# New load plan, order of steps and place of the second normalisation in a fused embedding, retention and int8 kernel

## The chip, the cores and the metric

The kernel runs on the 8 cores of one Trainium2 chip. Each core works on one row of 1024 token ids; no core talks to another. The metric is the device time of the slowest core in microseconds, median of several runs.

## What is computed

For each token `h` is a row of 256 numbers: 128 from a token table and 128 from a category table. Then come an attention-like block on the normalised rows and an int8 product on the rows normalised again:

```python
h = concat(token_table[x], category_table[x])             # 8 x 1024 x 256, fp32
h = h + attn(layernorm(h))
h = h + ffn(layernorm(h))
# attn: Q, K, V of 8 heads of 32; Q and K turned and scaled by position
scores = (Q @ K.T) * gamma_h ** (s - t) for s >= t, else 0
Y  = scores @ V                                           # then each head's row is normalised
z  = silu(X @ W_G) * (Yn * gn_weight + gn_bias)
attn = z @ W_O
# ffn
lhs_scale = max(absmax(row), 1e-12) / 127;  rhs_scale = the same per column
ffn = (round(lhs / lhs_scale) @ round(rhs / rhs_scale)) * lhs_scale * rhs_scale
```

## The kernel before

The 1024 tokens of a core are 8 tiles of 128. Each engine runs a stream of named steps, each with a tile number; the streams are written out by hand in `ORDER` (L55 to L127), and every step waits on counting semaphores of the steps it needs and of the buffers it frees. There is no loop over tiles outside these lists, so a step queued behind a waiting one waits too.

**Setup and loads.** SyncE (L339) issues the ids, the value weights, the query and key weights in two parts and the identity matrix. Then it waits for the rows of tile 0 (L346) and issues nine more: the cosine and sine tables (256 KB each, every value of half a head standing twice), `wg`, and five on the one semaphore `loaded_late` (`rhs`, `turn`, `causal`, `head_mean`, `gn`), and `wo`. GpSimd fetches the rows of each tile with an indirect DMA (`gather`, L376). VectorE subtracts each head's mean from the value weights before its list starts (L616 to L622). For fp32 accuracy each operand is split into a high part (ScalarE, `high_weights` L1036, `split_high` L911) and a low rest (VectorE `split_weights` L624, `split_low` L476; GpSimd `split_late` L388), and each product is three.

**Tile t, first half.** VectorE `stats1`, `aggregate1` (L460, L465), ScalarE `log_var1`, `rstd1` (L965, L970: the root as exp of a logarithm), VectorE `normalise1` (L469) gives `xhat`; TensorE `transpose_x` (L673), `project_qk`, `project_qk_rest`, `project_v` (L683 to L715). VectorE `rotate` (L482) multiplies with the two tables and GpSimd `add_rotated` adds. ScalarE's `copy_v` (L921) and `copy_qk` (L925), TensorE's `update`, `advance`, `scores`, `retain_first` and `retain_second` (L749 to L816) give the head outputs with a state that goes from tile to tile. `retain` of tile 0 also waits for the fetched `rhs` (L798). `gate_product` (L717) and five steps behind it give the gate; `variance`, `log_variance`, `y_rstd`, `scale_y`, `weigh_y`, `gate_y`, `output_high`, `output_low`, `output` lead to `residual` (L542), `h2`.

**Tile t, second half.** VectorE `stats2`, `aggregate2` (L547, L552); ScalarE `log_var2`, `rstd2` (L976, L981); VectorE `normalise2` (L556), `row_maximum` (L562), `row_scale` (L568), `row_inverse` (L573), `quantise` (L577, rounding by adding a large constant); TensorE `transpose_q` (L847), ScalarE `copy_q` (L1013), TensorE `ffn` (L865), VectorE `dequantise` (L584), GpSimd `add_result` (L432; VectorE for tile 7), and the store.

```python
def normalise2(t):
    dve.wait_ge(rstd2_done, t + 1)
    free_of(dve, q_done, t, RING)
    nc.vector.tensor_scalar(x2[:, t % RING, :], h2[:, t, :], mv2[:, t, 0:1], rstd2_sb[:, t:t + 1],
                            ALU.subtract, ALU.mult).then_inc(x2_done, 1)
```

The right operand `rhs` is rounded once in one step, `quantise_rhs` (L593), returned through TensorE (`return_rhs` L873) and fetched by ScalarE (`fetch_rhs` L1025). TensorE starts with 14 products of zeros (`warm_up`, L886, two records each), and has 14 more in its list; `keep_warm` (L891) is the same at the end.

## Time and profile before

| | |
|---|---|
| median of 3 runs | 97.57 us (97.46 to 97.8) |
| span of the profiled execution, slowest core (6) | 96.1 us |
| time of the profiled execution beside its span | not stated by the page |
| spans of all cores | 94.6 (core 4) to 96.1 us |
| mean granted TensorE clock | 1.000 on core 4, 0.982 on core 6 |
| busy on core 6 | TensorE 85%, VectorE 77%, ScalarE 64%, GpSimd 53% |
| loads and gathers | 4.0 MB and 1.05 MB on two queues |

The profile shows one execution on the slowest core. "Busy" is time in which an instruction of the engine ran; TensorE's instructions overlap, and most of its products appear as two records. The granted clock is a share of full speed: 1.00 is the upper level, 0.50 the lower. VectorE, ScalarE and GpSimd run their streams in order, so "idle before" names what an instruction waited for. Numbers like L473 are lines of the kernel before.

### The profile page before, as it was taken

What the parts mean: (1) busy time and instruction counts of PE and PEld (TensorE: products, weight loads), DVE (VectorE), ACT (ScalarE), POOL (GpSimd) and SP (SyncE); (2) the same over time, 40 slices, a digit from 0 to 9 for tenths busy, and PEclk for the clock granted to TensorE, in tenths of its full rate; (3) what the DMA queues carried; (4) which work ended last, traced back from release to release, by engine and by line L of the source; (5) the groups of instructions that cost most, each with busy time, mean ns of one, the idle gap of its engine ahead of it and who ended that gap; (6) DMA issues with size and microseconds to landing.
All of it is one profiled execution on the core that took longest, in us unless ns stands there. A gap on an engine that the chain in (4) does not pass through costs nothing.

```text
span 96.1 us, 2520 instructions; the slowest of 8 cores (94.6 to 96.1 us)
## 1 busy us (share of the span) xinstructions
PE 81.9 (85%) x882; PEld 65.3 (68%) x882; DVE 74.5 (77%) x192; ACT 61.4 (64%) x184; POOL 51.3 (53%) x63
## 2 busy tenths in 40 slices
PE   5965989989697999999999997999699999396760
PEld 5955969857555857778777875987397778265540
DVE  4078549499998299886977579998957998999960
ACT  5017032994785967698989894697879976832410
POOL 0695003939439991966952418724492975433060
PEclk9997599999999999999999999999999999999999
DMA  0793987121201121000100000000011110100113
GB/s 2 136 276 65 224 265 207 22 60 27 62 7 34 44 65 27 18 16 0 55 0 14 21 0 19 8 0 7 0 61 26 63 58 7 55 0 0 55 55 109
DMA packets 5484, 5.21 MB, mean 54 GB/s; under 512 B 1248, under 2 KB 4576, under 8 KB 5472
## 3 DMA queue, kind: packets, MB, share of 16 engines
q1 hardware_dynamic: 5088, 4.01, 16.0%
q0 software_dynamic: 384, 1.05, 4.2%
q8 instruction: 7, 0.11, 0.6%
q14 instruction: 5, 0.04, 0.2%
HBM read 3.48 MB, written 1.05 MB: 47 GB/s over the span
## 4 chain that ended last, share of the span: by engine, by line
PE 40%; DVE 26%; DMA 13%; issue 7%; ACT 6%; SPq 3%; POOLq 1%; POOL 1%; DVEq 0%; ACTq 0%
DMA h<-in_table,ids_sb 6%; DMA gn_sb<-in_gn 5%; DVE xhat L473 5%; PE bank_y L804 4%; PE bank_qk L692 4%; PE bank_s L786 4%; PE bank_g L729 4%; PE bank_v L713 3%; PE bank_o L838 3%; PE bank_qkt L746 3%; DVE rot_sin L487 3%; PE bank_y L808 2%; PE bank_g L770 2%; DVE g_den L516 2%; DVE rot_cos L486 2%
## 5 line engine op out<-in xcount | busy, mean ns | idle before, releaser
L406 POOL TENSOR_TENSOR qk_rot<-rot_cos,rot_sin 128x512 f32<-128x512 f32 x8 | 10.3, 1284 | 15.9 <-DVE rot_sin L487 15.8
L889 PE MATMUL bank_qkt<-zeros 128*128 128x128 f32 x56 | 10.5, 364 | 3.2 <-DMA ident<-in_ident 2.0
L889 PEld LDWEIGHTS bank_qkt<-zeros 128*128 128x128 f32 x56 | 10.0, 276 | 3.4 <-DMA ident<-in_ident 2.2
L934 ACT COPY qbd<-bank_qkt 32x256 f32<-32x256 f32 x32 | 11.5, 360 | 0.5 <-PE bank_qkt L746 0.2
L786 PE MATMUL bank_s<-qbd,kT 128*32 128x512 f32 (+3 forms) x128 | 10.2, 438 | 0.0
L380 POOL DMA_INDIRECT h<-in_table,ids_sb x8 | 8.3, 1040 | 3.5 <-DMA ids_sb<-in_ids 2.3
L398 POOL TENSOR_TENSOR y_lo<-y,y_hi 128x256 fp32r<-128x256 f32 x8 | 6.1, 761 | 7.4 <-ACT y_hi L993 7.4
L473 DVE TENSOR_SCALAR xhat<-h,mv,rstd_sb 128x256 f32<-128x256 f32 x8 | 7.1, 884 | 2.0 <-ACT rstd_sb L973 2.0
L435 POOL TENSOR_TENSOR res<-deq,h 128x256 f32<-128x256 f32 x7 | 5.2, 743 | 5.8 <-DVE deq L590 5.7
L423 POOL TENSOR_TENSOR zT<-yn,gates 128x256 f32<-128x256 f32 x7 | 5.2, 748 | 4.8 <-DVE yn L538 3.9
L486 DVE TENSOR_TENSOR rot_cos<-bank_qk,cos_sb 128x512 f32<-128x512 f32 x8 | 5.4, 674 | 3.1 <-PE bank_qk L698 3.1
L786 PEld LDWEIGHTS bank_s<-qbd,kT 128*32 128x32 f32 x128 | 4.9, 109 | 4.1 <-issue 2.0
L412 POOL TENSOR_SCALAR_AFFINE_SELECT sT<-sT 128x512 f32<-128x512 f32 x8 | 5.1, 643 | 3.4 <-ACT sT L945 3.3
L698 PE MATMUL bank_qk<-w_hi,xT_lo 128*128 128x512 f32 x16 | 5.4, 421 | 0.9 <-DVE xT_lo L479 0.9
L516 DVE TENSOR_SCALAR g_den<-g_exp 128x256 f32<-128x256 f32 x8 | 4.6, 571 | 1.5 <-ACT g_exp L951 1.5
L429 POOL TENSOR_TENSOR zT_lo<-zT,zT_hi 128x256 fp32r<-128x256 f32 x7 | 5.5, 780 | 0.5 <-ACT zT_hi L1011 0.5
L808 PE MATMUL bank_y<-qbd,state 128*32 128x128 f32 x112 | 5.7, 273 | 0.0
L692 PE MATMUL bank_qk<-w_hi,xT_hi 128*128 128x512 f32 x16 | 5.3, 411 | 0.3 <-ACT xT_hi L919 0.3
L487 DVE TENSOR_TENSOR rot_sin<-bank_qk,sin_sb 128x512 f32<-128x512 f32 x8 | 5.4, 676 | 0.0
L496 DVE TENSOR_TENSOR sT<-bank_s,causal 128x512 f32<-128x512 f32 x8 | 5.4, 674 | 0.0
L838 PE MATMUL bank_o<-wo_hi,zT_hi 128*128 128x256 f32 x16 | 3.8, 318 | 1.8 <-ACT zT_hi L1011 1.6
L919 ACT CAST xT_hi<-bank_v 128x256 fp32r<-128x256 f32 x6 | 2.2, 369 | 4.7 <-PE bank_v L680 3.7
(137 smaller groups left out, 245.4 us busy)
## 6 DMA issues: line engine op xcount, KB each, us to landing
out<-res SPq DMA_DIRECT2D x8, 128.0 KB, 1.9
w_sb<-in_w_qkv SPq DMA_DIRECT2D x3, 256.0 KB
v_turned<-v_sb SPq DMA_DIRECT2D x32, 16.0 KB, 1.8
cos_sb<-in_cos_t SPq DMA_DIRECT2D x1, 256.0 KB, 2.9
sin_sb<-in_sin_t SPq DMA_DIRECT2D x1, 256.0 KB, 5.1
wg_sb<-in_w_g SPq DMA_DIRECT2D x1, 256.0 KB, 5.7
rhs_sb<-in_rhs SPq DMA_DIRECT2D x1, 256.0 KB, 5.3
wo_sb<-in_w_o SPq DMA_DIRECT2D x1, 256.0 KB, 5.2
```

Source lines behind the costliest of these rows:

```text
L380: pool.indirect_dma_start(h0[:, t, :], None, table, bass.IndirectOffsetOnAxis(ap=ids_sb[:, t:t + 1], axis=0))\
L406: nc.gpsimd.tensor_tensor(qk_rot[:, t % QK_RING, :], rot_cos[:, t % RING, :], rot_sin[:, t % RING, :], ALU.add).then_inc(rot_added, 1)
L473: nc.vector.tensor_scalar(xhat[:, t % RING, :], h0[:, t, :], mv1[:, t, 0:1], rstd1_sb[:, t:t + 1], ALU.subtract, ALU.mult).then_inc(xhat_d ...
L486: nc.vector.tensor_tensor(rot_cos[:, t % RING, :], bank_qk[:, :], cos_sb[:, :], ALU.mult)
L487: nc.vector.tensor_tensor(pairs(rot_sin[:, t % RING, :]), swapped(bank_qk[:, :]), pairs(sin_sb[:, :]), ALU.mult).then_inc(rotated, 1)
L516: nc.vector.tensor_scalar(g_den[:, u % RING, :], g_exp[:, u % RING, :], EXP_MAX, 1.0, ALU.min, ALU.add)\
L692: pe.matmul(bank_qk[:, :], xT_hi[:, r, k, :], w[:, k, W_CUTS[0]], start=(n + k == 0), stop=False)
L786: ins = pe.matmul(ps_s[g][rows:rows + BLK, :, first:], kT[:, t % QK_RING, g, first:first + BLK], qbd[:, t % QK_RING, g, :, first:], start= ...
L808: ins = pe.matmul(ps_y[h * HD:h * HD + HD, g * P:g * P + P], state[:, t, g, :], qbd[:, t % QK_RING, g, h, :], start=False, stop=True)
L838: pe.matmul(ps_out, zT_hi[:, r, k, :], w[:, k, :], start=(n + k == 0), stop=False)
L889: pe.matmul(ps_qkt[:, 0, :], zeros[:, :], zeros[:, :], start=True, stop=True)
L934: nc.scalar.copy(qbd[rows, t % QK_RING, :, h, :], ps_qkt[rows, 0:HG, :])
```

## The change

What it does:

- Loads: ScalarE issues the query and key weights at its start; SyncE issues the rest without waiting for tile 0, in another order and with one semaphore each. The cosine and sine tables are half as long: the cosines are read twice, the sines are copied out with both signs by ScalarE (`sign_sin`). The identity and the matrix of head means are made on GpSimd (`make_identity`, `make_blocks`), and the gathers 0 to 6 stand one behind another.
- Setup: the centring of the value weights is three steps inside the lists, the middle one on ScalarE (`sum_wv`, `average_wv`, `centre_wv`); the rounding of `rhs` is `rhs_maximum`, `rhs_scales` (two), `rhs_inverse` and `quantise_rhs` (two), and its scales come back in a step of their own (`return_scale`, `fetch_scale`).
- Second normalisation: `normalise2` on VectorE is gone. ScalarE's `centre2` writes mean minus `h2`. Maximum and rounding work on that; since the deviation cancels in the rounded values it enters only `result_scale`, a 128 x 1 product, with the signs and the lower bound of the maximum set to match.
- TensorE has 18 products of zeros before its list and none in it; `keep_warm` stays at 12. All five lists are in a new order.

```diff
+AMAX_MIN = 1e-12 * EPS ** 0.5
...
-WARM_UP = 14
+WARM_UP = 18
...
-        warm_up 0  warm_up 1  warm_up 2  warm_up 3  warm_up 4  warm_up 5  warm_up 6  warm_up 7  transpose_x 0  warm_up 8
-        project_qk 0  project_qk_rest 0  project_v 0  transpose_x 1  warm_up 9  warm_up 10  warm_up 11  warm_up 12
-        warm_up 13  project_qk 1  project_qk_rest 1  transpose_qk 0  update 0  project_v 1  transpose_x 2  advance 0
...
+        transpose_x 0  project_qk 0  project_qk_rest 0  project_v 0  transpose_x 1  project_qk 1  update 0
+        transpose_qk 0  advance 0  project_qk_rest 1  transpose_x 2  gate_product 0  project_v 1  gate_rest 0
+        scores 0  project_v 2  transpose_qk 1  project_qk 2  project_qk_rest 2  transpose_x 3  gate_product 1
...
+        output_rest 5  keep_warm 3  keep_warm 4  keep_warm 5  keep_warm 6  keep_warm 7  output 6  keep_warm 8
+        output_rest 6  transpose_q 4  output 7  output_rest 7  ffn 4  keep_warm 9  keep_warm 10  transpose_q 5
+        transpose_q 6  ffn 5  ffn 6  transpose_q 7  keep_warm 11  ffn 7""",
...
-        stats1 0  aggregate1 0  split_weights 0  normalise1 0  split_weights 1  split_low 0  stats1 1  aggregate1 1
-        normalise1 1  rotate 0  split_low 1  stats1 2  aggregate1 2  normalise1 2  sum_state 0  rotate 1  quantise_rhs 0
...
+        sum_wv 0  split_weights 0  stats1 0  aggregate1 0  centre_wv 0  normalise1 0  stats1 1  aggregate1 1
+        split_weights 1  split_low 0  stats1 2  aggregate1 2  normalise1 1  rotate 0  rhs_maximum 0  stats1 3
+        split_low 1  normalise1 2  sum_state 0  rhs_scales 0  rotate 1  split_low 2  gate_denominator 0
...
+        weigh_y 6  result_scale 3  aggregate2 4  gate_denominator 7  dequantise 3  row_maximum 4  gate 7
+        row_scale 4  residual 5  result_scale 4  scale_y 7  stats2 5  weigh_y 7  row_inverse 4  gate_y 7
+        aggregate2 5  quantise 4  residual 6  output_low 7  stats2 6  aggregate2 6  row_maximum 5  residual 7
+        row_maximum 6  stats2 7  row_scale 5  row_scale 6  aggregate2 7  row_inverse 5  row_inverse 6  quantise 5
+        quantise 6  row_maximum 7  row_scale 7  result_scale 5  row_inverse 7  dequantise 4  quantise 7
+        dequantise 5  result_scale 6  dequantise 6  result_scale 7  dequantise 7  add_result 7""",
...
-        round_mean 0  high_weights 2  copy_v 0  log_var1 2  rstd1 2  copy_qk 0  high_weights 3  split_high 2
...
+        high_weights 0  average_wv 0  log_var1 0  rstd1 0  high_weights 1  split_high 0  sign_sin 0  log_var1 1
+        rstd1 1  log_var1 2  copy_v 0  rstd1 2  split_high 1  high_weights 2  copy_state 0  copy_qk 0  split_high 2
...
+        log_var1 4  copy_scores 0  copy_qk 1  gate_exp 1  split_high 3  log_var1 5  round_mean 0  square_y 0
...
+        gate_sigmoid 6  log_var2 3  square_y 7  copy_q 3  rstd2 3  gate_exp 7  centre2 4  log_var2 4  gate_log 7
+        gate_sigmoid 7  rstd2 4  log_variance 7  y_rstd 7  output_high 6  output_high 7  centre2 5  log_var2 5
+        copy_q 4  centre2 6  centre2 7  log_var2 6  rstd2 5  rstd2 6  copy_q 5  copy_q 6  log_var2 7  rstd2 7
+        copy_q 7""",
...
-        gather 0  gather 1  clear_q 0  clear_q 1  gather 2  add_rotated 0  gather 3  split_late 0  add_rotated 1
...
+        make_identity 0  clear_q 0  gather 0  gather 1  gather 2  gather 3  gather 4  gather 5  gather 6
+        add_rotated 0  split_late 0  clear_q 1  make_blocks 0  add_rotated 1  clear_q 2  mask_scores 0  clear_q 3
...
             sp.dma_start(w_sb[:, :, W_CUTS[1]], w_qkv[:, :, W_CUTS[1]]).then_inc(loaded_v, 16)
-            for cut in (slice(0, D), slice(D, 2 * D)):
-                sp.dma_start(w_sb[:, :, cut], w_qkv[:, :, cut]).then_inc(loaded_qk, 16)
-            sp.dma_start(ident[:, :], ident_d).then_inc(loaded_ident, 16)
-            sp.wait_ge(gathered[0], 16)
-            sp.dma_start(cos_sb[:, :], cos_t).then_inc(loaded_tab, 16)
-            sp.dma_start(sin_sb[:, :], sin_t).then_inc(loaded_tab, 16)
+            sp.dma_start(cos_sb[:, :, :], cos_t).then_inc(loaded_cos, 16)
+            sp.dma_start(sin_half[:, :, :], sin_t).then_inc(loaded_sin, 16)
             sp.dma_start(wg_sb[:, :, :], w_g).then_inc(loaded_g, 16)
-            for dst, src in ((rhs_sb[:, :, :], rhs), (turn_sb[:, :, :], turn), (causal[:, :], causal_d),
-                             (head_mean[:, :], mean_d), (gn_sb[:, :], gn)):
-                sp.dma_start(dst, src).then_inc(loaded_late, 16)
+            sp.dma_start(turn_sb[:, :, :], turn).then_inc(loaded_turn, 16)
+            sp.dma_start(causal[:, :], causal_d).then_inc(loaded_causal, 16)
+            sp.dma_start(rhs_sb[:, :, :], rhs).then_inc(loaded_rhs, 16)
+            sp.dma_start(gn_sb[:, :], gn).then_inc(loaded_gn, 16)
             sp.dma_start(wo_sb[:, :, :], w_o).then_inc(loaded_o, 16)
...
+            def make_identity(_):
+                nc.gpsimd.memset(head_mean[:, :], 1.0 / HD).then_inc(blank, 1)
+                nc.gpsimd.memset(ident[:, :], 0.0).then_inc(blank, 1)
+                pool.wait_ge(blank, 2)
+                nc.gpsimd.affine_select(out=ident[:, :], in_=ident[:, :], compare_op=ALU.not_equal, fill=1.0, base=0,
+                                        pattern=[[1, P]], channel_multiplier=-1).then_inc(ident_ready, 1)
...
-                nc.vector.tensor_tensor(rot_cos[:, t % RING, :], bank_qk[:, :], cos_sb[:, :], ALU.mult)
+                nc.vector.tensor_tensor(pairs(rot_cos[:, t % RING, :]), pairs(bank_qk[:, :]),
+                                        cos_sb[:, :, :].unsqueeze(2).to_broadcast([P, 2 * HEADS, 2, HD // 2]), ALU.mult)
...
-            def normalise2(t):
-                dve.wait_ge(rstd2_done, t + 1)
-                free_of(dve, q_done, t, RING)
-                nc.vector.tensor_scalar(x2[:, t % RING, :], h2[:, t, :], mv2[:, t, 0:1], rstd2_sb[:, t:t + 1],
-                                        ALU.subtract, ALU.mult).then_inc(x2_done, 1)
...
             def row_scale(t):
                 dve.wait_ge(amax_done, t + 1)
-                nc.vector.tensor_scalar(x2_scale[:, t:t + 1], amax[:, t:t + 1], 1e-12, 1.0 / QMAX,
+                nc.vector.tensor_scalar(x2_scale[:, t:t + 1], amax[:, t:t + 1], AMAX_MIN, -1.0 / QMAX,
                                         ALU.max, ALU.mult).then_inc(scale_done, 1)
+            def result_scale(t):
+                dve.wait_ge(scale_done, t + 1)
+                dve.wait_ge(rstd2_done, t + 1)
+                nc.vector.tensor_scalar(deq_scale[:, t:t + 1], x2_scale[:, t:t + 1], rstd2_sb[:, t:t + 1], -1.0,
+                                        ALU.mult, ALU.mult).then_inc(deq_scale_done, 1)
...
-                    dve.wait_ge(rhs_fetched, 1)
+                    dve.wait_ge(rhs_fetched, 2)
+                dve.wait_ge(deq_scale_done, t + 1)
                 free_of(dve, res_done, t, RING)
-                nc.vector.scalar_tensor_tensor(deq[:, t % RING, :], ps_acc[t], x2_scale[:, t:t + 1], rhs_scale[:, :],
+                nc.vector.scalar_tensor_tensor(deq[:, t % RING, :], ps_acc[t], deq_scale[:, t:t + 1], rhs_scale[:, :],
                                                ALU.mult, ALU.mult).then_inc(deq_done, 1)
...
-            def quantise_rhs(_):
-                dve.wait_ge(loaded_late, 16 * LATE_LOADS)
-                prepared(nc.vector.tensor_reduce(rq_amax[:, :], rhs_sb[:, :, :], AX.X, ALU.max,
-                                                 apply_absolute_value=True))
-                prepared(nc.vector.tensor_scalar(rq_scale[:, :], rq_amax[:, :], 1e-12, 1.0 / QMAX, ALU.max, ALU.mult))
-                marks["rhs_scale"] = n[0]
-                prepared(nc.vector.reciprocal(rq_inv[:, :], rq_scale[:, :]))
-                for m in range(KC):
-                    ins = nc.vector.tensor_scalar(rq_t[:, m, :], rhs_sb[:, m, :],
-                                                  rq_inv[:, m:m + 1], ROUND, ALU.mult, ALU.add)
-                ins.then_inc(rhs_quantised, 1)
+            def rhs_maximum(_):
+                dve.wait_ge(loaded_rhs, 16)
+                nc.vector.tensor_reduce(rq_amax[:, :], rhs_sb[:, :, :], AX.X, ALU.max, apply_absolute_value=True)\
+                  .then_inc(rhs_amax_done, 1)
+            def rhs_scales(m):
+                dve.wait_ge(rhs_amax_done, 1)
+                nc.vector.tensor_scalar(rq_scale[:, m:m + 1], rq_amax[:, m:m + 1], 1e-12, 1.0 / QMAX, ALU.max,
+                                        ALU.mult).then_inc(rhs_scale_done, 1)
...
+            def rhs_inverse(_):
+                dve.wait_ge(rhs_scale_done, KC)
+                nc.vector.reciprocal(rq_inv[:, :], rq_scale[:, :]).then_inc(rhs_inv_done, 1)
...
+            def quantise_rhs(m):
+                dve.wait_ge(rhs_inv_done, 1)
+                nc.vector.tensor_scalar(rq_t[:, m, :], rhs_sb[:, m, :], rq_inv[:, m:m + 1], ROUND, ALU.mult, ALU.add)\
+                  .then_inc(rhs_quantised, 1)
...
+            def sum_wv(_):
+                dve.wait_ge(loaded_v, 16)
+                nc.vector.tensor_reduce(wv_sum[:, :, :], wv, AX.X, ALU.add).then_inc(wv_summed, 1)
...
+            def centre_wv(_):
+                dve.wait_ge(wv_averaged, 1)
+                nc.vector.tensor_tensor(wv, wv, wv_mean[:, :, :].unsqueeze(3).to_broadcast([P, KC, HEADS, HD]),
+                                        ALU.subtract).then_inc(wv_centred, 1)
...
-            dve.wait_ge(loaded_v, 16)
-            wv = w_sb[:, :, W_CUTS[1]].rearrange("p c (h d) -> p c h d", d=HD)
-            prepared(nc.vector.tensor_reduce(wv_mean[:, :, :], wv, AX.X, ALU.add))
-            prepared(nc.vector.tensor_scalar(wv_mean[:, :, :], wv_mean[:, :, :], 1.0 / HD, None, ALU.mult))
-            prepared(nc.vector.tensor_tensor(wv, wv, wv_mean[:, :, :].unsqueeze(3).to_broadcast([P, KC, HEADS, HD]),
-                                             ALU.subtract))
...
-                    pe.wait_ge(rhs_fetched, 1)
+                    pe.wait_ge(lo_done, 2)
+                pe.wait_ge(v_copied, t + 1)
...
-                pe.wait_ge(rhs_quantised, 1)
-                pe.wait_ge(rhs_rows_done, 1)
+                pe.wait_ge(rhs_quantised, KC)
...
+                        ins = pe.transpose(rhs_t[:, c, m, :], rq_t[:, m, c * P:c * P + P], ident[:, :])
+                ins.then_inc(rhs_back, 1)
+            def return_scale(_):
+                pe.wait_ge(rhs_rows_done, 1)
+                pe.wait_ge(rhs_fetched, 1)
                 for m in range(KC):
-                    ins = pe.transpose(ps_var[:, m * P:m * P + P], rq_row[:, m, :], ident[:, :])
+                    ins = pe.transpose(bank_o[:, 1, m * P:m * P + P], rq_row[:, m, :], ident[:, :])
                 ins.then_inc(rhs_back, 1)
...
-            pe.wait_ge(loaded_ident, 16)
...
+            def centre2(t):
+                act.wait_ge(mv2_done, t + 1)
+                free_of(act, q_done, t, RING)
+                nc.scalar.activation(x2[:, t % RING, :], h2[:, t, :], ACT.Identity, bias=mv2[:, t, 0:1], scale=-1.0)\
+                  .then_inc(x2_done, 1)
...
-                                     rhs_t.rearrange("p m c n -> p (m c n)"), ACT.Copy, bias=-ROUND)
-                nc.scalar.copy(rhs_scale[:, :], ps_var).then_inc(rhs_fetched, 1)
+                                     rhs_t.rearrange("p m c n -> p (m c n)"), ACT.Copy, bias=-ROUND)\
+                  .then_inc(rhs_fetched, 1)
...
+            def average_wv(_):
+                act.wait_ge(wv_summed, 1)
+                nc.scalar.activation(wv_mean[:, :, :], wv_sum[:, :, :], ACT.Copy, scale=1.0 / HD)\
+                  .then_inc(wv_averaged, 1)
...
+            def sign_sin(_):
+                act.wait_ge(loaded_sin, 16)
+                signed = sin_sb[:, :].rearrange("p (h s e) -> p h s e", s=2, e=HD // 2)
+                nc.scalar.activation(signed[:, :, 0, :], sin_half[:, :, :], ACT.Copy, scale=-1.0)\
+                  .then_inc(signed_sin, 1)
+                nc.scalar.copy(signed[:, :, 1, :], sin_half[:, :, :]).then_inc(signed_sin, 1)
...
-                act.wait_ge(loaded_late, 16 * LATE_LOADS)
+                act.wait_ge(blocks_ready, 1)
...
-                        act.wait_ge(setup_dve, marks["centred"])
+                        act.wait_ge(wv_centred, 1)
...
+            for cut in (slice(0, D), slice(D, 2 * D)):
+                act.dma_start(w_sb[:, :, cut], w_qkv[:, :, cut]).then_inc(loaded_qk, 16)
...
-        cos_t[:, m, :, 0, :] = cos_t[:, m, :, 1, :] = amp * np.cos(ang)[:, None, :]
-        sin_t[:, m, :, 1, :] = amp * np.sin(ang)[:, None, :]
-        sin_t[:, m, :, 0, :] = -sin_t[:, m, :, 1, :]
+        cos_t[:, m] = amp * np.cos(ang)[:, None, :]
+        sin_t[:, m] = amp * np.sin(ang)[:, None, :]
```

## Rows read from the trace of the kernel before

**Rows 1.** The page: span of the slowest core, and of all.

```profile
span 96.1 us, 2520 instructions; the slowest of 8 cores (94.6 to 96.1 us)
```

**Rows 2.** Stretches of core 6: us, then busy us (x instructions) per engine, clock, DMA.

```profile
11.90:29.50 17.60, 15.15 (x137) 11.79 (x135) 14.61 (x28) 10.75 (x33) 8.72 (x9) 1.00 0.33 91
29.50:80.60 51.10, 49.16 (x645) 38.09 (x645) 41.79 (x113) 41.62 (x129) 31.83 (x40) 1.00 0.09 25
80.60:93.60 13.00, 8.91 (x61) 6.83 (x60) 11.75 (x41) 5.73 (x17) 5.24 (x7) 1.00 0.09 32
```

**Rows 3.** TensorE groups of core 6, 11.8 to 29.5 us: zeros (busy us, mean ns).

```profile
L889 PE MATMUL bank_qkt<-zeros 128*128 128x128 f32 x14 | 2.2, 286 | 0.0
```

**Rows 4.** Chain of waits in order of time: start us, us, what.

```profile
2.82 5.33 DMA h<-in_table,ids_sb
...
11.39 5.25 DMA gn_sb<-in_gn
...
18.22 1.62 DVE xhat L473
...
23.06 1.69 DVE rq_t L603
```

**Rows 5.** Stretches of core 6, columns as in rows 2.

```profile
4.00:5.00 1.00, 1.00 (x7) 1.00 (x6) 0.00 (x0) 0.00 (x0) 0.76 (x1) 1.00 1.00 346
...
8.00:12.00 4.00, 3.62 (x18) 3.63 (x19) 2.64 (x5) 0.99 (x3) 0.63 (x1) 0.57 0.73 143
```

**Rows 6.** Timeline of TensorE, core 6: start us, us, what [idle before].

```profile
1.13 5.20 PE L889 MATMUL bank_qkt<-zeros 128*128 128x128 f32 x28 [1.13 <-DVE zeros L607]
8.38 3.66 PE L889 MATMUL bank_qkt<-zeros 128*128 128x128 f32 x16 [2.05 <-DMA ident<-in_ident]
11.88 0.38 PE L680 MATMUL bank_v<-ident,xhat 128*128 128x128 f32 x2
...
29.49 0.44 PE L680 MATMUL bank_v<-ident,xhat 128*128 128x128 f32 x2 [0.82 <-DVE xhat L473]
```

**Rows 7.** The same on core 4.

```profile
8.14 2.05 PE L889 MATMUL bank_qkt<-zeros 128*128 128x128 f32 x16 [0.83 <-DMA ident<-in_ident]
10.13 0.44 PE L680 MATMUL bank_v<-ident,xhat 128*128 128x128 f32 x2
```

**Rows 8.** Instructions on `w_sb`: ns min/median/max, first and last start.

```profile
L343 SPq DMA_DIRECT2D w_sb<-in_w_qkv x2: 602/608/615, 2.0 to 2.6; - x2
L1044 ACT CAST w_hi<-w_sb x2: 613/829/1045, 6.9 to 7.9; 128x1024 fp32r<-128x1024 f32 x1, 128x512 fp32r<-128x512 f32 x1
L628 DVE TENSOR_TENSOR w_lo<-w_sb,w_hi x2: 683/937/1191, 8.8 to 10.2; 128x1024 fp32r<-128x1024 f32 x1, 128x512 fp32r<-128x512 f32 x1
```

**Rows 9.** Timeline of VectorE, core 6, columns as in rows 6.

```profile
13.04 0.41 DVE L463 BATCH_NORM_STATS2 stats_sb<-h 128x6 f32<-128x256 f32 x1
...
14.27 0.41 DVE L473 TENSOR_SCALAR xhat<-h,mv,rstd_sb 128x256 f32<-128x256 f32 x1 [0.60 <-ACT rstd_sb L973]
...
81.07 0.42 DVE L516 TENSOR_SCALAR g_den<-g_exp 128x256 f32<-128x256 f32 x1 [0.32 <-ACT g_exp L951]
...
84.41 0.83 DVE L559 TENSOR_SCALAR x<-h,mv,rstd_sb 128x256 f32<-128x256 f32 x1
...
93.19 0.42 DVE L654 TENSOR_TENSOR res<-deq,h 128x256 f32<-128x256 f32 x1 [0.26 <-POOL res L435]
```

**Rows 10.** Groups of core 6: names, shapes, count, busy us, mean ns, idle before.

```profile
L380 POOL DMA_INDIRECT h<-in_table,ids_sb x8 | 8.3, 1040 | 3.5 <-DMA ids_sb<-in_ids 2.3 <-issue 0.9
...
L486 DVE TENSOR_TENSOR rot_cos<-bank_qk,cos_sb 128x512 f32<-128x512 f32 x8 | 5.4, 674 | 3.1 <-PE bank_qk L698 3.1
...
L559 DVE TENSOR_SCALAR x<-h,mv,rstd_sb 128x256 f32<-128x256 f32 x8 | 4.4, 553 | 0.4 <-ACT rstd_sb L984 0.4
...
L998 ACT ACTIVATE ln_var<-bank_y,eps_col 128x256 f32<-128x256 f32 x8 | 3.8, 470 | 0.7 <-PE bank_y L824 0.5
...
L570 DVE TENSOR_SCALAR x_scale<-amax 128x1 f32<-128x1 f32 x8 | 1.1, 142 | 0.0
```

188 lines of the change are left out of this document (103 added, 85 removed).

## The prediction

> **What bounds the kernel now.** The page comes first: the slowest core spans 96.1 us [rows 1]. Its busy shares are averages over stages, so the second view cuts the slowest core into stretches [rows 2]. From 29.5 to 80.6 us TensorE is busy 49.16 of 51.10 us: there it is the bound, and only 1.94 us are unused. From 11.9 to 29.5 it is busy 15.15 of 17.60 us, but 2.2 of these are products of zeros [rows 3], so 4.65 us are not real work. From 80.6 on VectorE is the bound, busy 11.75 of 13.00 us. So three stages count: the start, which is latency; the middle, which is TensorE; the end, which is a VectorE chain.
>
> The chain of waits [rows 4] shows what holds the start. The rows of tile 0 land at 8.15 (2.82 + 5.33); SyncE waited for them before its other nine loads, and `gn_sb`, the last of the five on one shared semaphore, lands at 16.64. ScalarE stands before `mean_r` for it, with `copy_v 0` behind. Then VectorE has 1.62 us in one `xhat` and 1.69 us in the quantising of `rhs`, ahead of `split_low 2`, for which TensorE waits.
>
> The cores span 94.6 to 96.1 us [rows 1], and the clock tells them apart. Core 6, the slowest, is granted 0.57 of the clock from 8 to 12 us [rows 5]. There TensorE had stopped at 6.33, at the upper level, and resumed at 8.38 with zeros, and 16 records took 3.66 us [rows 6]; on core 4, the fastest, they took 2.05, so that the first transpose starts at 10.13 and not at 11.88 [rows 7]. That is about the 1.5 us between the spans.
>
> The page states no time for the profiled execution besides its span. I take the 1.5 us between 96.1 and the median of the runs, 97.57, as what lies around it, and as unchanged; each term is taken off 97.57.
>
> **A. The first transpose: -0.4.** In both orders `split_weights 0` stands before `normalise1 0`, and in the new one before `stats1 0` as well, so the path runs through the query and key weights. They were issued from 2.0, and `w_hi` began at 6.9 [rows 8]. Now ScalarE issues them from its start, some 1.2 us sooner, but SyncE's loads no longer wait and seven gathers follow each other: more traffic beside them. The landing lies between 5.7 (sooner by the full 1.2) and 9.1 (rival 2); I take 7.4, near the middle. Behind it stand 1.05 for `w_hi`, 1.19 for `w_lo` [rows 8], 1.64 from the start of the statistics to the end of `xhat`, as tile 1 has it (13.04 to 14.68 [rows 9]), and 0.2 for hand-overs: 11.48, against 11.88. At the low end tile 0 itself, landing at 8.15, allows 8.15 + 1.64 + 0.2 = 10.0. The identity comes from GpSimd before its first gather, while it would wait for the indices, so nothing waits for a load of it. ScalarE's two issues delay only its table load, which lies beside its wait for weights.
>
> **B. The clock: +0.9.** Eighteen `warm_up` are 36 records instead of 28; at 5.20/28 us each [rows 6] they end at 7.8, and nothing follows until 11.48. In core 6 the clock fell to the lower level (1.2 GHz) about 2.0 us after TensorE stopped, and was back (2.4 GHz) 3.4 us later [rows 5, 6]. The same from 7.8 gives 9.8 to 13.2. Of this 1.7 us lie on real work at half speed, 0.9 us lost. Before, the slow stretch fell on zeros and is already in the 11.88. Bounds: 0, as on core 4, and rival 4.
>
> The Trainium skill (TensorE: Matmul & The Clock Gate, Part 1: The HAM clock gate) calls the throttled clock the default, which activity releases. By that rule the longer pause costs every core something on tile 0, and B would be no less than this; core 4, which paused and kept its clock, is against it here.
>
> **C. From the first transpose to the steady part: -2.1.** Of the 4.65 us, 2.2 are zeros beside `transpose_x 0` and `1`, which the new order drops. `transpose_x 1` follows `project_v 0` directly; `round_mean` moves behind `gate_exp 1` and the shared semaphore is split, so `copy_v 0` no longer stands behind `gn_sb`. The rounding of `rhs` is cut into steps with others between them, and `retain` of tile 0 no longer waits for its results. Gathers 0 to 6 take 1.04 us each on GpSimd [rows 10] and leave its stream near 3 + 7 x 1.15 = 11 us, before `add_rotated 0` is due. New waits: `sign_sin` (two copies of 256 elements, at most 0.47 each by `ln_var` [rows 10]) ahead of `rotate 0`, and `split_late 0` on GpSimd ahead of `gate_product 0`; the first fits beside `project_qk 0`, with `copy_v 0` queued behind it. Placing the new order by hand with the durations of the rows, TensorE waits 0.4 for `xT_hi 0`, 0.7 for `rotate 0`, 0.8 for `add_rotated 0` and the first state, 0.6 for `copy_qk`: 2.5 us unused instead of 4.65. Bounds: 0 and -3.6.
>
> **D. The middle: -0.9.** No TensorE work goes. Of 1.94 us unused I take half, as VectorE gets lighter. It loses eight `normalise2` (553 ns each, 4.4 us) and gets eight `result_scale`, priced as `x_scale`, 142 ns: 1.1 us [rows 10]. `normalise2` has the form of `xhat`, and that takes 0.41 alone but 1.62 in front of GpSimd's work [rows 4, 9]. ScalarE gets eight `centre2` with a column as bias, priced as `ln_var`, 470 ns [rows 10]: 3.8 us, beside 41.6 busy of 51.1 [rows 2]. The smaller cosine table, read twice, changes nothing on VectorE by the nearest row, `rot_cos` with its PSUM operand at 674 ns [rows 10]; SyncE moves 256 KB less of tables. Bounds: -1.9, and +1.0 if ScalarE's new work lands ahead of what TensorE waits for.
>
> **E. The end: -0.95.** Behind `gate_product 7` VectorE has three `normalise2`; the first takes 0.83 [rows 9], the others about the 0.41 of `xhat` alone. In slots before the next instruction that is 0.75 + 0.35 + 0.35 = 1.45. Four `result_scale` in slots of 0.12 give back 0.5. Aggregate, logarithm, root and normalise before the maximum become aggregate, centre, maximum; this is hidden, as VectorE is full there. The last `dequantise`, `add_result` and store stay. Bounds: 0 and -1.6.
>
> Sum: 97.57 - 0.4 + 0.9 - 2.1 - 0.9 - 0.95 = 94.1 us.
>
> **Rivals.**
> 1. *Tile 0 is early and the clock holds.* For it: core 4's clock, and the 10.0 that tile 0 allows. A is -1.5 and B 0: 97.57 - 1.5 - 2.1 - 0.9 - 0.95 = 92.1. Against it: the pause before tile 0 gets longer. Chance 0.25.
> 2. *The weights land late.* In a full stretch the queues moved 346 GB/s [rows 5]. If three queues get equal parts, the 512 KB of ScalarE's have landed when 1536 KB have moved, 5.1 us at 300 GB/s behind a start near 4.0: 9.1. Tile 0 starts 1.7 later than in A: 95.8. Against it: `gather 0`, alone on its queue beside 0.8 MB on SyncE's, took 5.33 us to land [rows 4]; it got no equal part. The Trainium skill (DMA: Bandwidth & Descriptors, Queues, rings and completion order) says that each DMA engine takes turns between the rows that have work; that would be this case. Chance 0.12.
> 3. *The middle gives the lead back.* ScalarE with 3.8 us more, or GpSimd behind its gathers, paces tiles 3 to 7; TensorE's 49 us do not shrink but wait more. Then A to D come to nothing: 97.57 - 0.95 = 96.6. Against it: both engines are under 82% busy in the middle [rows 2]. Chance 0.15.
> 4. *Slower: the clock stays low through tiles 0 and 1.* The slow stretch in core 6 ended beside dense zeros, which the new order hasn't; it has some 5 us of real work with gaps until its first scores. At half speed all 5 us are lost instead of B's 0.9: 98.2. It decides once the low stretch reaches past about 20 us, where the gains are used up. Chance 0.08.
>
> **Numbers.** The forecast has 0.40: 94.1. The range reaches from below rival 1 to rival 3: 91.8 to 96.8. A measurement of this kernel tells about 0.3% (0.3 us) from no change. Slower takes rival 4 and an edge of rival 3: 0.09; the same 0.02; faster 0.89.
>
> **What would show it.** Right: the first transpose of the slowest core near 11.5, a granted clock near 0.5 that reaches onto tile 0; the transpose of tile 3 near 24 instead of 29.49 [rows 6]; `gn_sb` gone from the chain; under 1.5 us unused in the middle; and the way from the last `g_den` (81.07) to the last `res` (93.19 + 0.42 [rows 9]) 11.6 instead of 12.5 us. Wrong: `xT_hi 0` after 13, a low clock after 14, VectorE waiting for `centre2` at the end, TensorE waiting for ScalarE's copies in the middle.

## The result, and the profile after

The changed kernel takes 96.91 us (median of 17 runs, 96.33 to 97.68) against 97.8 for the kernel before in the same session (17 runs): a ratio of 0.9935, 95% interval 0.9909 to 0.9961. Faster, but by 0.9 us instead of the 3.5 that were forecast, and just outside the range. The page of after:

```profile
span 95.3 us, 2514 instructions; the slowest of 8 cores (94.3 to 95.3 us)
PE 79.6 (84%) x862; PEld 63.5 (67%) x862; DVE 69.3 (73%) x192; ACT 62.7 (66%) x195; POOL 51.6 (54%) x68
PEclk9999955599999999999999999999999999999955
DMA  0999960000000000000000010200002001100023
GB/s 2 133 286 285 275 248 12 0 14 14 13 20 23 6 14 21 7 5 23 7 3 24 21 41 3 76 14 0 0 3 68 19 6 62 40 16 0 0 97 123
```

The slowest core is core 5 now. VectorE is busy 5.2 us less than before, where 3.3 were forecast, and ScalarE 1.3 more, where 3.8 were: its eight `centre2` alone take 4.1, and other work of it got less. What is new stands in the rows of the clock and of DMA, in 40 slices of 2.4 us: the DMA engines are over 90% busy without a break from 2.4 to 12 us, and TensorE's clock is low from 12 to 19 us and at the end. The chain of waits (start, us, what):

```profile
2.88 8.48 DMA h<-in_table,ids_sb
11.39 0.44 DVE stats_sb L499
12.03 0.58 DVE w_sb L660
12.63 0.42 DVE xhat L509
14.41 2.05 PE bank_qk L744 x4
17.31 1.29 PE bank_v L765 x6
```

Against [rows 4]: the rows of tile 0 take 8.48 us to land, not 5.33, and the start hangs on them, not on the weights. `gn_sb` is gone from the chain. TensorE's timeline of core 5 (start, us, what, idle before) and four stretches (length, then busy us of TensorE, its weight loads, VectorE, ScalarE, GpSimd; clock, DMA share, GB/s):

```profile
1.12 6.30 PE L948 MATMUL bank_qkt<-zeros 128*128 128x128 f32 x36 [1.12 <-DVE zeros L664]
13.19 0.66 PE L732 MATMUL bank_v<-ident,xhat 128*128 128x128 f32 x2 [5.77 <-DVE xhat L509]
14.41 1.19 PE L744 MATMUL bank_qk<-w_hi,xT_hi 128*128 128x512 f32 x2 [0.55 <-ACT xT_hi L979]
18.39 0.63 PE L732 MATMUL bank_y<-ident,xhat 128*128 128x128 f32 x2
```

```profile
12.00:14.00 2.00, 0.66 (x2) 0.29 (x2) 1.94 (x6) 1.23 (x4) 0.00 (x0) 0.55 0.77 275
16.00:18.00 2.00, 2.00 (x9) 1.72 (x8) 0.56 (x1) 0.00 (x0) 0.00 (x0) 0.50 0.00 0
18.00:20.00 2.00, 1.54 (x7) 1.09 (x7) 2.00 (x6) 1.32 (x4) 1.18 (x1) 0.74 0.00 0
28.10:80.70 52.60, 50.35 (x679) 40.23 (x679) 42.87 (x115) 44.37 (x141) 32.47 (x40) 1.00 0.07 20
```

TensorE pauses 5.77 us ahead of tile 0, and from 12 to some 19 us its clock is at the lower level: tile 0's products take twice their time, and the second tile's transpose starts 5.2 us after the first. In the steady part, from the transpose of tile 3 to the last `g_den`, 52.60 − 50.35 = 2.25 us of TensorE are unused. Groups of instructions on VectorE and ScalarE (busy us, mean ns), and the end on VectorE with two of GpSimd's rows:

```profile
L575 DVE TENSOR_SCALAR yn<-y_scaled,gn_sb 128x128 f32<-128x128 f32 x16 | 9.4, 625 | 0.1
L509 DVE TENSOR_SCALAR xhat<-h,mv,rstd_sb 128x256 f32<-128x256 f32 x8 | 3.7, 465 | 0.1
L607 DVE TENSOR_SCALAR deq_scale<-x_scale,rstd_sb 128x1 f32<-128x1 f32 x8 | 1.7, 208 | 0.1
L1051 ACT ACTIVATE x<-h,mv 128x256 f32<-128x256 f32 x8 | 4.1, 506 | 2.2 <-DVE mv L591 2.1
```

```profile
79.46 1.00 DVE L575 TENSOR_SCALAR yn<-y_scaled,gn_sb 128x128 f32<-128x128 f32 x2
80.70 0.29 DVE L553 TENSOR_SCALAR g_den<-g_exp 128x256 f32<-128x256 f32 x1
83.76 1.04 DVE L575 TENSOR_SCALAR yn<-y_scaled,gn_sb 128x128 f32<-128x128 f32 x2
92.70 0.42 DVE L703 TENSOR_TENSOR res<-deq,h 128x256 f32<-128x256 f32 x1
```

```profile
79.58 0.79 POOL L434 TENSOR_TENSOR y_lo<-y,y_hi 128x256 fp32r<-128x256 f32 x1 [0.46 <-ACT y_hi L1060]
83.99 0.73 POOL L465 TENSOR_TENSOR zT_lo<-zT,zT_hi 128x256 fp32r<-128x256 f32 x1 [0.52 <-ACT zT_hi L1078]
```

`yn`, the group norm's weight and bias, is an instruction that the change doesn't touch, and yet it takes 625 ns instead of 354, 4.4 us more on VectorE. `xhat` went the other way, from 884 ns to 465. In the kernel before (core 6) the two were

```profile
L473 DVE TENSOR_SCALAR xhat<-h,mv,rstd_sb 128x256 f32<-128x256 f32 x8 | 7.1, 884 | 2.0 <-ACT rstd_sb L973 2.0
L538 DVE TENSOR_SCALAR yn<-y_scaled,gn_sb 128x128 f32<-128x128 f32 x16 | 5.0, 354 | 0.0
```

In the middle VectorE didn't get lighter: it is busy 42.87 us there, against 41.79 before [rows 2]. `yn` stretches beside GpSimd's work: the pair at 79.46 ends at 80.46, GpSimd's `y_lo` at 80.37; the pair at 83.76 ends at 84.80, `zT_lo` at 84.72. From the last `g_den` to the end of the last `res` it is 93.12 − 80.70 = 12.42 us, against 12.54 [rows 9].

So the account for the slowest cores, 96.1 to 95.3: first transpose 11.88 to 13.19, +1.3; from it to the last `g_den` 69.19 to 67.51, −1.7; from there to the last `res` −0.1; behind it 2.5 to 2.2, −0.3. Together −0.8.

### The profile page after: what moved, and what is told of

The parts are those of the page before. It is cut to its first block, busy times and chain, and to the rows that moved or that the text cites. A ratio compares the mean times of both kernels' runs of the same rounds, so it can differ in the third digit from the quotient of the medians.

```text
span 95.3 us, 2514 instructions; the slowest of 8 cores (94.3 to 95.3 us)
## 1 busy us (share of the span) xinstructions
PE 79.6 (84%) x862; PEld 63.5 (67%) x862; DVE 69.3 (73%) x192; ACT 62.7 (66%) x195; POOL 51.6 (54%) x68
## 3 DMA queue, kind: packets, MB, share of 16 engines
q1 hardware_dynamic: 4256, 3.09, 11.2%
## 4 chain that ended last, share of the span: by engine, by line
PE 35%; DVE 22%; ACT 17%; DMA 11%; issue 10%; POOL 2%; DVEq 0%; ACTq 0%
DMA h<-in_table,ids_sb 9%; PE bank_qk L744 6%; ACT qbd L994 4%; PE bank_s L838 4%; DVE yn L575 4%; PE bank_v L765 4%; PE bank_qk L750 3%; PE bank_g L822 3%; PE bank_qkt L798 2%; DVE g_den L553 2%; DVE q_big L618 2%; DMA ids_sb<-in_ids 2%; PE bank_o L891 2%; DVE stats_sb L587 2%; PE bank_y L857 2%
## 5 line engine op out<-in xcount | busy, mean ns | idle before, releaser
L994 ACT COPY qbd<-bank_qkt 32x256 f32<-32x256 f32 x32 | 11.6, 362 | 0.3
L838 PE MATMUL bank_s<-qbd,kT 128*32 128x384 f32 (+3 forms) x128 | 10.3, 438 | 0.5 <-ACT kT L995 0.5
L575 DVE TENSOR_SCALAR yn<-y_scaled,gn_sb 128x128 f32<-128x128 f32 x16 | 9.4, 625 | 0.1
L398 POOL DMA_INDIRECT h<-in_table,ids_sb x8 | 7.8, 974 | 2.1 <-issue 1.8
L732 PE MATMUL bank_v<-ident,xhat 128*128 128x128 f32 x12 | 2.7, 306 | 6.2 <-DVE xhat L509 6.2
L948 PE MATMUL bank_qkt<-zeros 128*128 128x128 f32 x36 | 6.3, 356 | 1.1 <-DVE zeros L664 1.1
L744 PE MATMUL bank_qk<-w_hi,xT_hi 128*128 128x512 f32 x16 | 6.0, 461 | 1.0 <-ACT xT_hi L979 1.0
L948 PEld LDWEIGHTS bank_qkt<-zeros 128*128 128x128 f32 x36 | 6.1, 269 | 1.1 <-DVE zeros L664 1.1
L732 PEld LDWEIGHTS bank_v<-ident,xhat 128*128 128x128 f32 x12 | 1.4, 151 | 6.9 <-issue 5.9
L1051 ACT ACTIVATE x<-h,mv 128x256 f32<-128x256 f32 x8 | 4.1, 506 | 2.2 <-DVE mv L591 2.1
```

Source lines behind the costliest of these rows:

```text
L398: pool.indirect_dma_start(h0[:, t, :], None, table, bass.IndirectOffsetOnAxis(ap=ids_sb[:, t:t + 1], axis=0))\
L575: ins = nc.vector.tensor_scalar(yn[:, t % RING, g, :], y_scaled[:, t % RING, g, :], gn_sb[:, g:g + 1], gn_sb[:, HG + g:HG + g + 1], ALU.mu ...
L744: pe.matmul(bank_qk[:, :], xT_hi[:, r, k, :], w[:, k, W_CUTS[0]], start=(n + k == 0), stop=False)
L838: ins = pe.matmul(ps_s[g][rows:rows + BLK, :, first:], kT[:, t % QK_RING, g, first:first + BLK], qbd[:, t % QK_RING, g, :, first:], start= ...
L948: pe.matmul(ps_qkt[:, 0, :], zeros[:, :], zeros[:, :], start=True, stop=True)
L994: nc.scalar.copy(qbd[rows, t % QK_RING, :, h, :], ps_qkt[rows, 0:HG, :])
```

## The experiments

Ratios are to the kernel before, run beside each; the changed kernel's is 0.9935. "Held" means that SyncE waits for `gathered[0]`.

**What delays tile 0, and what the low clock costs.** a1_hold puts back the wait that the change dropped; it has no other edit:

```
+            sp.wait_ge(gathered[0], 16)
             sp.dma_start(cos_sb[:, :, :], cos_t).then_inc(loaded_cos, 16)
```

> The changed kernel with one wait put back: SyncE issues its third and later loads only once the rows of tile 0 have landed. Theory (the start is late because gather 0 lands at 11.4 beside 3 MB of loads): gather 0 lands near 8 again, the first transpose moves from 12.1-13.3 to about 10.3-11, the clock is still lost for some cores, and the time falls by 1.5 to 3 us, to a ratio against the kernel before of 0.965 to 0.98. Rival (the lead is lost in the middle, the start is hidden): ratio 0.99 or more, the first transpose earlier but the end unchanged. Second rival (cos, sin and wg now land too late): rotate 0 waits for a load near 14 and the gain is under 1 us.

Measured: 95.62 us, ratio 0.9793 (0.9751 to 0.9835). Core 0:

```profile
7.71 0.34 SPq L365 DMA_DIRECT2D cos_sb<-in_cos_t  x1
8.51 1.23 DVE L678 TENSOR_TENSOR w_lo<-w_sb,w_hi 128x1024 fp32r<-128x1024 f32 x1 [1.08 <-ACT w_hi L1131]
9.66 0.42 DVE L500 BATCH_NORM_STATS2 stats_sb<-h 128x6 f32<-128x256 f32 x1
```

`gather 0` has landed before 7.71, when SyncE goes on; the first transposes start at 11.2 to 11.7 on the eight cores instead of 12.1 to 13.3. The eight early loads were what delayed it. Now the weights' path of the prediction's term A is the limit: VectorE waits 1.08 us for `w_hi`, and the statistics of a tile that is there stand behind `w_lo`. Its sum for that path, 11.48, lies in the measured 11.2 to 11.7.

a2_warm has the loads as in the change, and `WARM_UP = 42` instead of 18:

> The changed kernel with 42 products of zeros ahead of the list instead of 18, which last to about 12.6 us; the loads stay as they are. Theory (half speed on tiles 0 and 1 costs about 3 us): the clock stays at the upper level, transposes 1 follows the first by about 3.2 us instead of 5.2, and the time falls by 2 to 3 us, ratio 0.965 to 0.975. Rival (the first tiles are latency of the other engines, so the clock costs nothing there): ratio 0.99 or more, at a mean granted clock of 0.98 or more.

Measured: 95.88 us, ratio 0.982 (0.9777 to 0.9863). On core 4, with the clock at 1.00 throughout the start:

```profile
13.05 0.38 PE L732 MATMUL bank_v<-ident,xhat 128*128 128x128 f32 x2
16.17 0.38 PE L732 MATMUL bank_y<-ident,xhat 128*128 128x128 f32 x2
```

The zeros end at 12.2 to 14.1 and even delay tile 0 on most cores, and still it pays: the two transposes are 3.1 us apart, not 5.2. So the low clock costs 2.1 us at the start. From the first transpose to the last `g_den` it is 65.5 or 65.6 us on six of the eight cores (65.7 and 66.9 on the others), against 67.5 in the change and 69.2 before.

a3_hold_warm has both edits (29 `warm_up`):

> Both edits, with 29 products of zeros (to about 10.2 us). Theory: the first transpose near 10.3 at the upper clock and the time 4 to 5 us under the changed kernel's, ratio 0.94 to 0.955; if both effects are one and the same microseconds, no better than the better of the two. Rival (the middle gives a lead back): the transposes of tiles 3 to 7 are earlier by less and less, and the ratio stays above 0.975.

Measured: 96.7 us, ratio 0.9881 (0.9837 to 0.9926), clearly worse than a1_hold alone, and not better than a2_warm (the two intervals overlap at the edge). Cores 4 and 5 keep their clock, but on core 1 the second transpose comes at 18.2. On core 4 VectorE waits 0.84 us for the held `rhs_sb`, with the split of tile 1 behind it, and the transpose of tile 2 follows that of tile 1 by 5.8 us instead of 4.1 in a2_warm. What holds core 1 is taken up at e3_all below.

b2_no_hold drops the same wait of SyncE from the kernel *before*:

> The kernel before with the wait for the rows of tile 0 taken out of SyncE's loads, and nothing else. Theory (the unheld loads delay gather 0): gather 0 lands at 10 to 11.5 instead of 8.2, the first transpose moves by 1 to 3 us, gn_sb lands some 3 us sooner, and the time is 0.5 us less to 1.5 us more. Rival (GpSimd's seven gathers, not SyncE's loads, delay gather 0): gather 0 still lands near 8.2 and the kernel is 1 to 2 us faster, since gn_sb is no longer waited for.

Measured: 98.35 us, ratio 1.0061 (1.0025 to 1.0096). There too the early loads cost: the statistics of tile 0 start at 8.5 to 9.6 instead of 7.7 to 8.4, less late than I expected, and the first transposes at 10.7 to 13.2 instead of 9.9 to 12.0, with the clock low in the zeros on seven cores instead of two. The way from there to the last `g_den` gets shorter, 67.7 to 68.6 us against 68.9 to 70.5, and gives back all but 0.6%.

c2_gathers keeps SyncE's loads early and instead holds gathers 2 to 6 on GpSimd until `gather 0` has landed:

> The kernel after with gathers 2 to 6 held on GpSimd until gather 0 has landed, and clear_q 1 ahead of them; SyncE's eight loads stay unheld. It tells which traffic delays gather 0. Theory that SyncE's 1.2 MB of loads do (held, they gave 9.3 to 9.9 as the start of the statistics): here gather 0 still lets the statistics start at 10.3 to 11.4 and the time stays at 96.7 to 97.0 us. Rival: the gathers behind it on its own queue do: the statistics start before 9.9, the first transpose near 11.3, 95.5 to 96.0 us. Between: both share it.

Measured: 96.89 us, ratio 0.9936 (0.9898 to 0.9974), as in the change. The first `xhat` starts at 11.4 to 12.4 (the change 11.6 to 12.7, a1_hold 10.6 to 11.1). The gathers behind it on its own queue are a small part of the delay; the loads of the other queues are most of it.

**What the centring on ScalarE is worth.** b1_centre makes that part of the change alone in the kernel before; a4_normalise takes it alone out of the kernel after.

```
-        normalise2 4  ...  dequantise 4          (VectorE, before)
+        result_scale 4  dequantise 4
-        log_var2 4  rstd2 4                      (ScalarE)
+        centre2 4  log_var2 4  rstd2 4
```

> The kernel before with one part of the change alone: ScalarE centres the residual row and VectorE makes the result's scale, in place of normalise2; loads, setup and all other orders stay. Theory (term E): VectorE's chain behind gate_product 7 loses three normalise2 and gains small result_scale, 0.6 to 1.0 us less from the last g_den to the last res (12.5 to about 11.7), TensorE's middle unchanged: 96.9 to 97.2 us against 97.8. Rival 1: the deviation's logarithm and root stand behind centre2 on ScalarE and the other VectorE work moves up only to wait for ScalarE: 97.6 to 98.0. Rival 2: ScalarE's 4 us more delay what TensorE waits for in the middle: over 98.1.

> The kernel after with normalise2 back on VectorE ahead of each maximum, no centre2 and no result_scale; logarithm and root of the deviation stand where centre2 stood. Theory that the centring is worth something at the end: three normalise2 of 0.4 to 0.8 us return to the end, its way from the last g_den to the last res grows from 12.3 to 13.0 or more, 97.6 to 98.2 us. Rival: the end of the new order has lost the gain to weigh_y beside GpSimd and to small waits, so the way stays under 12.6 and the time at 96.7 to 97.2.

Measured: b1_centre 98.46 us, ratio 1.0057 (1.0018 to 1.0096); a4_normalise 98.25 us, ratio 1.0057 (1.0024 to 1.0089). In the old order the part gives nothing: from the last `g_den` to the last `res` the cores with a full clock take 12.73 us, those of before 12.54. Three `result_scale` of 0.20 now stand among the last `dequantise`, and GpSimd's work holds another instruction instead (`zT` takes 0.99 there, 0.41 before). In the new order the same part is worth 1.2% of the time: without it core 2, with its clock low at the end, ends so

```profile
80.55 0.29 DVE L553 TENSOR_SCALAR g_den<-g_exp 128x256 f32<-128x256 f32 x1 [0.57 <-ACT g_exp L1010]
93.79 0.42 DVE L702 TENSOR_TENSOR res<-deq,h 128x256 f32<-128x256 f32 x1
```

which is 13.66 us (13.47 on the cores that keep their clock) against 12.2 to 12.4 with it. The size of term E was about right for taking three `normalise2` away (1.2 us), but it was taken off the end of the old order, 12.54 us; the new order's own end is 0.9 to 1.1 us longer.

The same two runs tell what stretches `yn`. Its group in a4_normalise, then in b1_centre:

```profile
L575 DVE TENSOR_SCALAR yn<-y_scaled,gn_sb 128x128 f32<-128x128 f32 x16 | 8.5, 570 | 0.1
L541 DVE TENSOR_SCALAR yn<-y_scaled,gn_sb 128x128 f32<-128x128 f32 x16 | 5.0, 354 | 0.0
```

The old order without `normalise2` keeps its 354 ns; the new order with `normalise2` has 570. So 3.5 of the 4.4 us come with the rest of the change, its new order first of all, in which GpSimd's steps stretch `yn` and no longer `xhat`; only 0.9 come with the centring. That 4.4 us is also what the eight `normalise2` had cost [rows 10] is chance.

**What the stretched `yn` costs.** d1_yn_form keeps two instructions, in the form with two inputs:

```
-   tensor_scalar(yn[g], y_scaled[g], gn_sb[:, g:g+1], gn_sb[:, HG+g:HG+g+1], mult, add)
+   scalar_tensor_tensor(yn[g], y_scaled[g], gn_sb[:, g:g+1], gn_sb[:, HG+g:HG+g+1].to_broadcast([P, P]), mult, add)
```

> The kernel after with weigh_y's two instructions in the form with two inputs (the bias as a broadcast tile operand, scalar_tensor_tensor) in place of tensor_scalar; the same values. Theory: the one-input form ends only when GpSimd's running operation ends, which gave 625 ns as mean and 1.04 us for the two at 83.76; the two-input form isn't held, so yn takes 250 to 330 ns each, VectorE loses some 4 us of busy time, the end gets 0.4 to 0.6 shorter (11.8 instead of 12.3), and the time is 96.2 to 96.5 us. Rival 1: yn is stretched whatever its form (port or bank shared with GpSimd): mean over 550 ns, 96.9. Rival 2: yn gets short but something else ends last: mean under 330 ns, time 96.8 to 97.0.

Measured: 97.31 us, ratio 0.9963 (0.9933 to 0.9993), `yn` 643 ns. The form isn't the point: my theory of the one-input form is refuted. d2_yn_psum makes one instruction of the two, by moving the weight into `scale_y`, which reads PSUM:

```
 scale_y:  for g: scalar_tensor_tensor(y_scaled[g], ps_y[g], gn_sb[:, g:g+1], y_rstd[g], mult, mult)
 weigh_y:  tensor_tensor(yn, y_scaled, gn_sb[:, HG:2*HG] broadcast, add)
```

> The kernel after with the group norm's weight moved into scale_y (two instructions of 128 elements that read PSUM) and only the bias left in weigh_y (one tensor_tensor of 256 elements, the bias broadcast); same values. Theory: tensor_tensor and instructions that read PSUM aren't held by GpSimd's running operation, so y_scaled takes about 0.30 x 2 and yn 0.41, together 1.0 us on VectorE wherever it stands, against 0.42 + 0.59 alone and 0.42 + 1.04 beside GpSimd: the two places at the end give 0.4 each, the end is 11.7 to 12.0 us instead of 12.3, 96.3 to 96.6 us. Rival: yn is stretched in this form too (over 0.6 us), 96.9 or more. Second rival: the end doesn't depend on it: yn short, end still 12.2 or more.

Measured: 96.0 us, ratio 0.9853 (0.9808 to 0.9897), 0.8 us less than the change. The group of `yn`, its place at the end with GpSimd's row (core 1), and the steady part:

```profile
L576 DVE TENSOR_TENSOR yn<-y_scaled,gn_sb x8: 392/412/1453, 37.0 to 83.0; 128x256 f32<-128x256 f32 x8
L567 DVE SCALAR_TENSOR_TENSOR y_scaled<-bank_y,gn_sb,y_rstd x16: 320/343/353, 36.4 to 82.4; 128x128 f32<-128x128 f32 x16
```

```profile
83.00 1.00 POOL L465 TENSOR_TENSOR zT_lo<-zT,zT_hi 128x256 fp32r<-128x256 f32 x1 [0.52 <-ACT zT_hi L1079]
83.01 0.41 DVE L576 TENSOR_TENSOR yn<-y_scaled,gn_sb 128x256 f32<-128x256 f32 x1
83.45 0.83 DVE L689 TENSOR_TENSOR zT<-yn,gates 128x256 f32<-128x256 f32 x1
```

```profile
28.30:79.90 51.60, 50.24 (x679) 40.31 (x679) 40.64 (x115) 44.44 (x142) 33.00 (x40) 1.00 0.07 21
```

`y_scaled` never takes over 353 ns; `yn`, in SBUF alone, still took 1453 once. At 83.0 it is `yn` that goes first and GpSimd's instruction that takes 1.00 instead of 0.73, and then `zT` takes 0.83. So two inputs don't protect an instruction, and the two engines hold each other up where both work on SBUF. The run changed two things at once, one instruction instead of two and the weight in an instruction that reads PSUM, so which of them helps isn't shown. `xhat` went from 465 to 538 ns in it: part of the stretch moved there. The gain is 1.0 us in the steady part (52.60 to 51.60; TensorE's unused time 2.25 to 1.36) and about 0.1 at the end, where I had expected all of it. The change's trace shows how VectorE reaches TensorE there:

```profile
36.69 1.83 DVE L575 TENSOR_SCALAR yn<-y_scaled,gn_sb 128x128 f32<-128x128 f32 x2
39.04 0.21 DVE L546 TENSOR_TENSOR state_sum<-bank_g,state 128x64 f32<-128x64 f32 x1
39.30 0.63 PE L822 MATMUL bank_g<-state_sum,turn_sb 128*128 128x32 f32 x4 [0.57 <-DVE state_sum L546]
```

The pair stands ahead of `state_sum`, for which TensorE waits 0.57; with the new form that wait is gone from the steady part.

e2_end_warm adds `keep_warm 12` to `14` ahead of `transpose_q 5`, against the low clock at the end:

> The kernel after with three more keep_warm (six products of zeros) ahead of transpose_q 5, in TensorE's idle 1.2 us near 87.7 to 88.9. Theory: TensorE's clock falls there on most cores and costs 0.3 us on the last transpose and products; filled, the clock stays high to the last res and the end is 0.2 to 0.35 us shorter, 96.5 to 96.8 us. Rival: the fall comes from elsewhere, or zeros stand ahead of real work as long as they save: 96.8 to 97.1.

Measured: 97.04 us, ratio 0.9948 (0.9912 to 0.9984): nothing that can be told from the change. The clock holds to the last `res` on all eight cores, and their ends take 12.22 to 12.26 us; in the change it is 12.23 to 12.25 on the cores that keep their clock to the last `res` and 12.29 to 12.42 on the four others. The low clock at the end costs 0.05 to 0.2 us, less than I expected.

**Towards a version that beats both.** e1_early holds the loads, puts `stats1 0  aggregate1 0` ahead of `split_weights 0` and `normalise1 0` ahead of `centre_wv 0`, and takes 29 `warm_up`; e3_all adds the forms of d2_yn_psum and the `keep_warm` of e2_end_warm.

> The kernel after with SyncE's loads from cos on held until gather 0 has landed; stats1 0 and aggregate1 0 ahead of split_weights 0 on VectorE, normalise1 0 ahead of centre_wv 0; logarithm and root of tile 0 ahead of average_wv on ScalarE; rhs_maximum behind sum_state 0; 29 warm_up. Theory: tile 0 is ready at 8, so the order put the weights' and the value weights' work ahead of it for nothing: the first transpose starts at 9.8 to 10.3 instead of 11.3, behind zeros that reach it, so the clock holds on most cores: 93.6 to 94.6 us. Rival 1: the clock falls all the same on some core and that core sets the time: 95.5 to 96. Rival 2: later loads (wg, rhs, turn) are now what tiles 0 and 1 wait for: transposes of tile 3 not before 25.5, 95.0 to 95.8.

> e1_early with the forms of d2_yn_psum and the three keep_warm of e2_end_warm: if all three theories hold, 0.5 to 0.8 us under e1_early, 93.0 to 93.9; if only the start counts, the same as e1_early.

Measured: e1_early 96.56 us (8 runs, before 97.5), e3_all 95.26. Cores 4 to 7 end as expected, with spans of 90.6 to 91.6 and 89.0 to 90.9; cores 0 to 3 take some 3 us more, in every run, and there is no interval for these two. On core 1 of e3_all, TensorE's and ScalarE's timelines:

```profile
10.39 0.38 PE L734 MATMUL bank_v<-ident,xhat 128*128 128x128 f32 x2
```

```profile
13.28 0.37 ACT L981 CAST xT_hi<-bank_v 128x256 fp32r<-128x256 f32 x1 [2.11 <-remote]
```

The transposes are recorded as done at 10.77, and ScalarE, whose split waits for nothing but them in the kernel's text, starts at 13.28; on cores 4 to 7 it follows at once. The same gap, ScalarE idle for 1.5 to 2.3 us, is on cores 0 to 3 in a3_hold_warm. Three more runs looked for its cause and for a way around:

> e3_all with 36 warm_up instead of 29. Theory that the wait of some 2 us on cores 0 to 3 comes with the place in TensorE's stream (record 122 in three kernels): it now falls among the zeros (a gap near record 120 of them, about 9.5 to 13 us on cores 0 to 3) and none behind the first transpose. Rival, the held loads delay something of tile 0 itself whatever stands ahead: no gap in the zeros, ScalarE's first split still at 12.8 to 13.3 on cores 0 to 3. Time by both 95.0 to 95.6 us, on cores 4 to 7 spans of 89.5 to 90.5.

> e3_all with the 18 warm_up of the kernel after. Theory of the place in the stream: no wait behind the first transpose on any core (as in a1_hold); the first transposes at 9.8 to 10.4, but the clock low over tiles 0 and 1 on most cores, 2 us: 94.2 to 95.0 us. Rival (held loads): ScalarE's first split at 12.8 or later on cores 0 to 3, 96 or more.

> The kernel after with the forms of d2_yn_psum and 38 warm_up, loads unheld, order as in after. If the clock's cost (a2_warm: 1.1 us less than after) and weigh_y's (d2_yn_psum: 0.8 less) add up: 94.8 to 95.2 us. Rival, the zeros now end last and eat the earlier VectorE: 95.5 or more.

Measured: f1_zeros36 94.35 us, ratio 0.9697 (0.9644 to 0.9749); f2_zeros18 93.9 us, ratio 0.9642 (0.9584 to 0.9699); f3_forms_warm 94.51 us, ratio 0.9704 (0.9644 to 0.9765). In f1 ScalarE's first split is at 12.9 to 13.5 on cores 0 to 3 again. On cores 0 to 2 the gap still lies behind the transposes; on core 3 it lies among the zeros, whose last record is at 13.02 after 1.04 idle, with no gap behind the transposes. In f2, with half the zeros, the first split is at 11.0 to 11.1 on these cores. So the place in TensorE's stream doesn't decide it: in e1, e3 and f1 these cores go on near 13 us, whatever stands there. The held loads alone don't make the gap either (f2 and a1_hold have them too): it comes with the loads held *and* 58 records of zeros or more. In f3, unheld with 76 records, ScalarE of core 1 alone has it (1.58 idle), and core 3 has 1.09 and 0.48 idle among its zeros. What happens near 13 us stays open. In f3 the two shown costs add up without the hold: the ratios of a2_warm and d2_yn_psum together give 0.974, and 0.9704 was measured, whose interval holds it, with 38 instead of 42 `warm_up`.

f2_zeros18 has the lowest time, 3.6% under the kernel before, though its interval overlaps those of f1 and f3. Its core 0, the one with the longest span (91.6):

```profile
10.04 0.41 PE L734 MATMUL bank_v<-ident,xhat 128*128 128x128 f32 x2 [3.26 <-DVE xhat L510]
11.56 1.19 PE L746 MATMUL bank_qk<-w_hi,xT_hi 128*128 128x512 f32 x2 [1.11 <-issue]
15.54 0.63 PE L734 MATMUL bank_y<-ident,xhat 128*128 128x128 f32 x2
```

It still pays for the clock on tile 0; cores 2, 3 and 4, which keep theirs, have spans of 89.3 to 90.0.

## Why the prediction was wrong, term by term

**A, the first transpose, −0.4: measured +1.3.** This is the step that failed most. It took the weights as the last thing to arrive and gave tile 0 its old landing of 8.15, although the same paragraph named "more traffic beside them". The traffic was priced on the weights alone, in rival 2; it hit the gather, whose rows landed at 11.36. a1_hold gives back 1.3 us of the time with one wait, b2_no_hold loses 0.6% in the old kernel by dropping it. The weights came too late as well, at about 8.1 instead of 7.4, but in the change nothing waited for that. With the wait back, the first transposes start at 11.2 to 11.7, where A had them: what failed was the landing of tile 0 alone. The first sign of being wrong, `xT_hi 0` after 13, came with it (13.89).

With three queues loaded, and 275 to 286 GB/s moved between 4.8 and 12 us, `gather 0` took 8.48 us instead of 5.33; in c2_gathers its own queue was cleared behind it, and it was hardly sooner. The Trainium skill (DMA: Bandwidth & Descriptors, Queues, rings and completion order) has each DMA engine take turns between the rows that have work, as rival 2 says. The trace agrees as far as the loads of other queues held the gather up; what share each queue got it doesn't show.

**B, the clock, +0.9: measured +2.1.** The mechanism was right, only its size was off. The working let the clock be back 3.4 us after its fall, as in core 6 beside dense zeros [rows 5, 6]. Here it was low for 6.8 us, over the rest of the pause and real work with gaps, so all of tile 0 and part of tile 1 ran at the lower level (1.2 GHz). That is the mechanism of rival 4, on all eight cores, though it ended at 17.7 to 19.4 us, short of its deciding point. The second sign of being wrong, a low clock after 14, came too. The Trainium skill (TensorE: Matmul & The Clock Gate, Part 1: The HAM clock gate) calls the throttled clock the default, which activity releases. The trace agrees: the pause of 5.77 us on core 5, and the like on the others, cost every core its clock, and it came back under work. Core 4 before, which spoke against it, had paused for 0.83 us only [rows 7].

**C and D together, −3.0: measured −3.8 at full clock** (69.2 to 67.5, of which 2.1 are B's). The placing by hand of C held: the transpose of tile 3 is at 28.08 and not near 24 because A and B stand in front of it. In a2_warm, at full clock, it follows the first transpose by 12.9 us, and 11.48 + 12.9 is 24.4; in the change it follows by 14.9. **D** by itself failed: TensorE's unused time didn't fall under 1.5 us but is 2.25 (from tile 3's transpose), 0.3 more than before instead of 0.9 less, though with 679 records in the stretch instead of 645; so C alone gave some 4.1 and not 2.1, part of it by work that moved behind the transpose of tile 3. "As VectorE gets lighter" was wrong in the middle: VectorE is busy 42.87 us there, not under the 41.79 of before, with `yn` stretched. d2_yn_psum, which takes part of that away, brings the unused time to 1.36.

**E, the end, −0.95: measured −0.1.** The mis-sized term is the rest of the end, not the three `normalise2`: a4_normalise shows 1.2 us for them. The sum held everything else in the end fixed, but `dequantise 3` (0.4) moved behind the last `g_den`, the four `result_scale` took 0.20 each instead of slots of 0.12, `weigh_y 7` came to stand beside GpSimd's `zT_lo` (1.04 instead of 0.60), and the lower clock cost core 5 up to 0.2. Part is also where it was read: before, the end takes 12.5 us on four cores, core 6 among them, and 13.0 to 13.4 on the four others, and in the change 12.2 to 12.4 on all. VectorE did not wait for `centre2` there, as the prediction said. Rival 3 was near in time and wrong in mechanism: the middle's engines did not pace TensorE through ScalarE or the gathers.

## What to carry to other kernels

A wait ahead of loads may be a reservation: before it is dropped, ask which transfer in flight it protected, and price the new traffic on the earliest item of the chain first. Where VectorE and GpSimd work on SBUF side by side, a new order can move the stretch from one instruction to another, so look at every instruction's mean before and after, not only at those that the change touches; one instruction instead of two may help, but no run here shows that by itself. Zeros that reach the first real product keep TensorE's clock: here 24 more `warm_up` beat 5 us of quiet by 1.1 us. With the loads held, though, the version with 18 came out lowest, since with more of them four cores went on late for a reason that stays open.

## What the runs showed of the hardware

- Instructions of VectorE on SBUF can be held up until GpSimd's running instruction ends, and end 0.08 to 0.3 us behind it: in the one-input form (`yn` pairs of 0.59 alone, 1.00 to 2.03 beside it), in the two-input scalar form (643 ns as mean) and as `tensor_tensor` (0.83, 1.45 against 0.41). `y_scaled`, which reads PSUM, took 353 ns at most in d2_yn_psum. It goes both ways: GpSimd's `zT_lo` took 1.00 where `yn` went first (d2_yn_psum), 0.73 in the change.
- Which instruction is stretched follows the order: from before to the change `xhat` went from 884 to 465 ns and `yn` from 354 to 625; with the change but for the centring (a4_normalise) `yn` has 570, with the centring alone (b1_centre) 354.
- In the change the granted clock fell to the lower level 4 to 5 us after TensorE had stopped and stayed there for 6.8 us, into real work, on all eight cores.
- With the loads held and 58 or more records of zeros, ScalarE went on with the first transposes 1 to 3 us after their recorded end, on cores 0 to 3 only (in f1_zeros36 on cores 0 to 2; unheld, on one core of one kernel). The cause stays open.
